# Edge pass of a graph layer: the one-hots of the sums are made after the copies of the sums, and the segment ends are turned in the middle of the products that spread q

## The chip, the core and the metric

The kernel runs on one core of one Trainium2 chip. The metric is device time in microseconds of one execution, and the median of three executions is compared. Five engines work side by side, each through its own list of instructions in order, and they meet only at semaphores: TensorE (PE in the profile, PEld for its weight loads), VectorE (DVE), ScalarE (ACT), GpSimd (POOL) and SyncE (SP), which issues most transfers.

## The reference, cut to what matters

A layer over 6250 nodes of width 256 and 100000 edges sorted by destination: a graph attention with 4 heads of 64, beside it a dense mixer on the same normalised nodes, then a dense mixture of 8 experts. Only the edge part concerns this change:

```python
q = (x @ Wq + bq).reshape(N, H, C); k = ...; v = ...
alpha = jnp.sum(q[dst] * k[src], axis=-1) / jnp.sqrt(jnp.float32(C))
amax = jax.ops.segment_max(alpha, dst, num_segments=N)
a = jnp.exp(alpha - amax[dst])
denom = jax.ops.segment_sum(a, dst, num_segments=N) + 1e-16
wv = jax.ops.segment_sum(a[:, :, None] * v[src], dst, num_segments=N)
out = wv / denom[:, :, None]
```

## The kernel before, in words

Everything but the edge pass is the same in both kernels. The edges stand in slots of 128 (one edge a partition), each slot within one window of 128 destination nodes. Four slots are a **half group**; there are 208 of them (NHF), and the edge pass is one loop over steps i = 0 to 219, written out, in which every engine does its share of several half groups at once. The phase of a step is c = i mod 8, because 8 half groups make a **chunk**, over which the segment maxima are taken. LAG is 11: what is added up in step i is half group i - 11.

What each engine does in step i, in its own order:

- **GpSimd** gathers the rows k and v of the source nodes (`gather`, L839), several half groups ahead.
- **VectorE** makes the one-hots that spread q (L1798), multiplies the gathered k by the spread q (`products`, L1805), sums to scores (`scores`, L1811), multiplies v by its weight (`weigh`, L1859), and adds the sums of a window onto the node (`add_up`, L1873, or L1868 to L1871 at the first half group of a chunk). In phase 0 it also scans the scores of a chunk (L1821, L1825), in phase 1 it joins slot to slot (`carries`, L1832 to L1842), in phase 2 it takes scores less maxima (`differences`, L1848 to L1850), in phase 3 it makes a factor (`open_factor`, L1854).
- **TensorE** does a piece of the dense mixer (`mix`), waits until ScalarE has copied the sums before (`acc_copied`), clears the sums' banks (`clear`, L1335), adds up half group i - 11 with eight matmul records (`gather_up`, L1342), and spreads q for half group i + 2 with four products (`spread_q`, L1330, eight records). In phase 1 it starts the step with the **segment ends** (L1353, L1354): two columns, of `segF` and of `segB`, are turned into rows. In phase 2 it turns the exponentials back (L1382, L1383) before it adds up.
- **ScalarE** makes the **one-hots of the sums** (`sum_keys`, four L948 and one L951, into one of two buffers `keys`), copies the sums of the half group before from the PSUM banks to the nodes (`new_windows`, L968, which signals `acc_copied`), and does its part of the mixer (gelu L942, sqrt L929, copies L919 and L933). In phase 1 it copies the turned ends to a row (L986), in phase 2 it takes the exponentials (L991, L993, after a table load), in phase 3 it spreads the weights into the ring (`spread_weights`, L960).

A step of ScalarE stands in this order: `sum_keys` of half group i - 11, in phase 3 `spread_weights`, `new_windows` of half group i - 12, in phase 1 the ends' copy, in phase 2 the exponentials, then the mixer's part. The copy of sums waits for `agg_ps`, the signal of the last matmul of `gather_up`. The segment ends wait for `acc_copied` too, since they are written into banks that the copy reads, and for `seg_max` from VectorE. The copied ends are waited for by VectorE's `carries` and by TensorE's `clear` in phase 1. `spread_weights` waits for L1383 and for the sums of the half group before, and `weigh` in phase 3 waits for `spread_weights`.

Of the kernel before, what the change touches and what calls it, by code (L numbers as in the profile page):

```python
# [15 lines left out]
P = 128  # L16
# [4 lines left out]
def ds(start, size):  # L21
    return bass.ds(start, size)


def gps_layer_kernel(nc, x, src, dst, etype, edge_emb, Wq, bq, Wk, bk, Wv, bv, Ws, bs,
# [5 lines left out]
    H, C = 4, 64  # L31
# [31 lines left out]
    HG = G // 2  # L63
    NHF = 2 * NGR
# [9 lines left out]
    CH = 8  # L74
    CS = CH * HG
    NCH = NHF // CH
    LAG = CH + 3
# [49 lines left out]
    def dense(c, m):  # L127

        return m * (U // PIECES) + (c - SHIFT) // PIECES, (c - SHIFT) % PIECES
# [9 lines left out]
    with ExitStack() as ctx:  # L139
        def sb(name, shape, dt):  # L140
            return ctx.enter_context(nc.sbuf_tensor(name, shape, dt))
# [3 lines left out]
        def sem(name):  # L145
            if name not in sems:
                sems[name] = ctx.enter_context(nc.semaphore(name))
            return sems[name]
# [3 lines left out]
        ident = sb("ident", [P, P], F32)  # L152
# [77 lines left out]
        def mid(name, shape, dt):  # L230
            return late.enter_context(nc.sbuf_tensor(name, shape, dt))
# [19 lines left out]
        segF = mid("segF", [CS * H, P], F32)  # L251
        segB = mid("segB", [CS * H, P], F32)
# [41 lines left out]
        def bank(i, a=0, b=512):  # L294
            return ps[:, 512 * i + a:512 * i + b]
# [101 lines left out]
        PS_END = [bank(b, AC, AC + CS * H)[0:1, :] for b in (1, 3)]  # L397
# [447 lines left out]
        def _(act):  # L845
# [99 lines left out]
            def sum_keys(j):  # L945
                key = keys[j % 2]
                for g in range(HG):
                    ins = act.activation(key[:, g * P:(g + 1) * P], iota_f[:, :], ACT.Abs, bias=relC[:, ds(j * HG + g, 1)], scale=-1.0)  # L948
                ins.then_inc(sem("far_made"), 1)
                act.wait_ge(sem("far_made"), j + 1)  # L950
                act.activation(key[:, :], key[:, :], ACT.Relu, bias=1.0, scale=-1.0).then_inc(sem("sum_keys"), 1)  # L951
# [18 lines left out]

            def step(i, c, m):
                known = isinstance(i, int)
                if not known or 0 <= i - LAG < NHF:
                    sum_keys(i - LAG)
                if c % CH == 3 and (not known or i >= LAG and i - LAG < NHF):
                    kk = m * (U // CH) + (c - LAG) // CH
                    act.wait_ge(sem("ex_T"), kk + 1)
                    if not known or i > LAG:
                        act.wait_ge(sem("agg_ps"), i - LAG)
                    spread_weights(kk)  # L980
                if not known or i >= LAG + 1:
                    new_windows(i - (LAG + 1))
                if c % CH == 1 and CH < i < CH + 1 + NHF:
                    kk = m * (U // CH) + (c - (CH + 1)) // CH
                    act.wait_ge(sem("ends_T"), kk + 1)
                    act.activation(links_row[:, :].rearrange("p (a x) -> p a x", a=2)[:, :, 1:1 + WL].rearrange("p a (h s) -> p a h s", h=H)[:, :, :, 0:CS],  # L986
                                   PS_ENDS.rearrange("p a (h s) -> p a h s", h=H), ACT.Copy).then_inc(sem("links_in"), 1)
                if c % CH == 2 and (not known or i >= CH + 2 and i - (CH + 2) < NHF):
                    kk = m * (U // CH) + (c - (CH + 2)) // CH
                    act.wait_ge(sem("open_diff"), kk + 1)  # L990
                    act.activation(open_m[:, 0:H], open_m[:, 0:H], ACT.Exp).then_inc(sem("open_ex"), 1)  # L991
                    act.wait_ge(sem("diff_made"), kk + 1)
                    act.activation(segD[:, :], segD[:, :], ACT.Exp).then_inc(sem("ex_made"), 1)  # L993
                g, p = dense(c, m)
                mix(g, p)
# [75 lines left out]
        def _(pe):  # L1071
# [245 lines left out]
            def windows_of(i):  # L1317
                return nc.values_load_multi_w_load_instructions(wrow[0:1, ds(i * HG, HG)], engines=(pe.engine,), min_val=0, max_val=NW - 1,
                                                                skip_runtime_bounds_check_because=IN_RANGE)[1]

            def places_of(j):
                return nc.values_load_multi_w_load_instructions(slot_w[0:1, ds(j * HG + 1, HG - 1)], engines=(pe.engine,), min_val=0, max_val=HG - 1,
                                                                skip_runtime_bounds_check_because=IN_RANGE)[1]

            def spread_q(i, c, win):
                pe.wait_ge(sem("ohT_made"), i + 1)
                if not isinstance(i, int) or i >= 1:
                    pe.wait_ge(sem("prod_made"), i)
                for g in range(HG):
                    last = pe.matmul(ps[:, 2048 + D * g:2048 + D * (g + 1)], ohT[c % 2][:, g * P:(g + 1) * P], nodes[:, ds(win[g] * AC + HG * AC, D)], start=True, stop=True)  # L1330
                last.then_inc(sem("qg_ps"), 1)

# [12 lines left out]
            def step(i, c, m):  # L1345
                known = isinstance(i, int)
                k = lambda d: m * (U // CH) + (c - d) // CH
                if c % CH == 1 and CH < i < CH + 1 + NHF:
                    if i > LAG:
                        pe.wait_ge(sem("acc_copied"), i - LAG)  # L1350
                    pe.wait_ge(sem("seg_max"), k(CH + 1) + 1)
                    pe.sem_inc(sem("begun"), 1)
                    pe.matmul(PS_END[0], segF[:, P - 1:P], ident[0:CS * H, 0:CS * H], start=True, stop=True)  # L1353
                    pe.matmul(PS_END[1], segB[:, 0:1], ident[0:CS * H, 0:CS * H], start=True, stop=True).then_inc(sem("ends_T"), 1)  # L1354
                g, p = dense(c, m)
                mix(g, p)
                place = places_of(i - LAG) if not known or 0 <= i - LAG < NHF else None
                win = windows_of(i + 2) if not known or i + 2 < NHF else None
                if i > LAG:
                    pe.wait_ge(sem("acc_copied"), i - LAG)  # L1360
                if i == LAG:
                    pe.wait_ge(sem("a_made"), 1)
                    pe.wait_ge(sem("pass_zero"), 1)
                if c % CH == 1 and CH < i < CH + 1 + NHF:
                    pe.wait_ge(sem("links_in"), k(CH + 1) + 1)
                if 0 <= i - LAG < NHF:
                    clear(AC if i == LAG else 4)
                if i > LAG:
                    pe.wait_ge(sem("acc_made"), i - LAG)
                if c % CH == 3 and 0 <= i - LAG < NHF:  # L1370
                    pe.wait_ge(sem("open_f"), k(LAG) + 1)
                if c % CH == CH - 1 and i < NHF:
                    pe.wait_ge(sem("alpha_made"), i + 1)
                    if i >= CH:
                        pe.wait_ge(sem("diff_made"), k(0))
                    pe.sem_inc(sem("begun"), 1)
                    pe.transpose(PS_AL[0:CS * H, :], alpha[c // CH % 2][:, :], ident[:, :]).then_inc(sem("al_T"), 1)
                if c % CH == 2 and CH + 2 <= i < CH + 2 + NHF:
                    pe.wait_ge(sem("open_ex"), k(CH + 2) + 1)
                    pe.wait_ge(sem("ex_made"), k(CH + 2) + 1)  # L1380
                    pe.sem_inc(sem("begun"), 1)
                    pe.matmul(PS_OPEN, ones_row[:, :], open_m[:, 0:H], start=True, stop=True).then_inc(sem("open_T"), 1)  # L1382
                    pe.transpose(PS_EX, segD[:, :], ident[0:CS * H, 0:CS * H]).then_inc(sem("ex_T"), 1)  # L1383
                if 0 <= i - LAG < NHF:
                    gather_up(i - LAG, place)
                if c % CH == 1 and CH < i < CH + 1 + NHF:
                    pe.wait_ge(sem("carry_made"), k(CH + 1) + 1)
                    pe.sem_inc(sem("begun"), 1)
                    for a in range(2):
                        last = pe.matmul(PS_CAR[0:CS * H, a:a + 1], carry[:, a * CS * H:(a + 1) * CS * H], ones_row[:, 0:1], start=True, stop=True)  # L1390
                    last.then_inc(sem("carry_T"), 1)
                mix_behind(g, p)
                if win:
                    spread_q(i + 2, c + 2, win)
            spread_q(0, 0, windows_of(0))
            mix_turn(0, TG)
            spread_q(1, 1, windows_of(1))
# [678 lines left out]
```

## Time and profile before

| | |
|---|---|
| median of 3 executions | 2734.81 us (2724.80 to 2739.62) |
| the profiled execution | 2729.24 us, its span 2727.4 us, so 1.84 us lie outside the span |
| mean granted TensorE clock | 0.959 |
| the edge pass with all engines in step | about 520 to 1773 us of the span |

A row of the trace names line, engine, operation, what is written and what is read. Matmul records have a start that was observed and an end that is modelled; a float32 product is two records. A bracket at the end of a row is the idle time of the engine before it and what ended it: "remote" is a signal that the profile can't place, "issue" is a start without any wait that it shows.

### The profile page before, as it was taken

The numbers are of one execution on the slowest core, as the hardware profiler recorded it, in microseconds if no ns is written. First come the engines' busy times: TensorE is split into PE (matmuls) and PEld (weight loads), VectorE is DVE, ScalarE is ACT, GpSimd is POOL, SyncE is SP. The second block draws the span as 40 slices with busy tenths as digits, with TensorE's granted clock in tenths as the row PEclk, the third lists the DMA queues.
The fourth block names the chain that finished last, engine by engine and source line by source line (L and its number), as shares of the span: only waits on it lengthen the run. The fifth ranks groups of instructions, "written<-read, shape, count | busy, mean of one in ns | idle before, by whom it ended". The sixth has DMA issues, their size and how long they took to land.

```text
span 2727.4 us, 40434 instructions
## 1 busy us (share of the span) xinstructions
PE 2429.8 (89%) x13040; PEld 2027.3 (74%) x13040; DVE 2027.6 (74%) x3411; ACT 1357.1 (50%) x2575; POOL 959.0 (35%) x890
## 2 busy tenths in 40 slices
PE   6378995689999989999999999758999999999998
PEld 4257774477777777777777777648888888888898
DVE  6797454588888988888888888756666666666665
ACT  5421110256556665566566565564555555555553
POOL 0240004566676776676677776400000000000000
PEclk9689998899999999999999999979999999999999
DMA  5031456576676676676676676530000000000000
GB/s 159 28 118 33 139 178 197 164 212 200 196 216 205 200 221 187 201 212 201 201 214 203 204 217 196 150 92 9 14 16 16 16 16 16 16 16 14 14 9 12
DMA packets 186670, 336.16 MB, mean 123 GB/s; under 512 B 28104, under 2 KB 125680, under 8 KB 186438
## 3 DMA queue, kind: packets, MB, share of 16 engines
q0 software_dynamic: 67104, 219.09, 27.0%
q1 hardware_dynamic: 119366, 114.51, 13.8%
q8 instruction: 113, 1.85, 0.3%
q14 instruction: 87, 0.71, 0.1%
HBM read 293.82 MB, written 40.48 MB: 123 GB/s over the span
## 4 chain that ended last, share of the span: by engine, by line
PE 57%; DVE 20%; ACT 7%; issue 7%; another core or an unknown queue 6%; DVEq 1%; ACTq 1%; POOL 0%; DMA 0%; SPq 0%; POOLq 0%
PE ps L1451 20%; PE ps L1461 10%; PE ps L1342 6%; PE ps L1196 5%; PE ps L1330 4%; DVE ring L1805 4%; DVE ring L1859 3%; ACT keys L948 2%; ACT nodes L968 2%; DVE rows L1548 2%; PE ps L1275 2%; DVE alpha L1811 2%; PE ps L1109 2%; DVE nodes L1873 1%
## 5 line engine op out<-in xcount | busy, mean ns | idle before, releaser
L839 POOL DMA_INDIRECT ring<-kv_rows,idx x832 | 907.0, 1090 | 658.9 <-issue 255.0
L1451 PE MATMUL ps<-f_split,e_up 128*128 128x512 f32 (+1 forms) x1664 | 502.8, 383 | 7.9 <-DVE e_low L2018 7.5
L1330 PE MATMUL ps<-nodes,ohT 128*128 x1664 | 419.4, 396 | 71.4 <-DVE ring L1805 53.6
L1342 PE MATMUL ps<-ring,keys 128*128 128x260 f32 x1664 | 427.6, 401 | 5.5 <-DVE open_f L1854 2.0
L1330 PEld LDWEIGHTS ps<-nodes,ohT 128*128 128x128 f32 x1664 | 315.4, 196 | 148.7 <-issue 106.6
L1034 ACT ACTIVATE f_more<-ps,e_rest 128x512 f32<-128x512 f32 (+1 forms) x416 | 289.1, 745 | 267.6 <-PE ps L1451 266.9
L1994 DVE TENSOR_TENSOR f_split<-f_more,f_split 128x1024 fp32r<-128x1024 f32 (+1 forms) x208 | 242.0, 1164 | 238.8 <-ACT f_split L1040 235.2
L1451 PEld LDWEIGHTS ps<-f_split,e_up 128*128 128x128 f32 x1664 | 306.3, 190 | 56.0 <-DVE e_low L2018 8.3
L1342 PEld LDWEIGHTS ps<-ring,keys 128*128 128x128 f32 x1664 | 308.9, 196 | 46.9 <-DVE nodes L1873 4.8
L1451 PE MATMUL ps<-f_split,e_low 128*128 128x512 f32 (+1 forms) x832 | 315.9, 380 | 0.0
L1805 DVE TENSOR_TENSOR ring<-ring,ps 128x1024 f32<-128x1024 f32 x208 | 252.2, 1213 | 71.9 <-remote 52.0
L1461 PE MATMUL ps<-e_up,f_split 128*128 128x256 f32 x1568 | 287.6, 284 | 4.0 <-DVE nodes L2010 4.0
L1859 DVE TENSOR_TENSOR ring<-ring 128x1024 f32<-128x1024 f32 x208 | 253.0, 1216 | 18.9 <-ACT ring L960 18.7
L948 ACT ACTIVATE keys<-iota_f,relC 128x128 f32<-128x128 f32 x832 | 263.4, 391 | 0.0
L1461 PEld LDWEIGHTS ps<-e_up,f_split 128*128 128x128 f32 x1568 | 251.6, 192 | 11.2 <-issue 5.0
L1811 DVE TENSOR_REDUCE alpha<-ring 128x16 f32<-128x1024 f32 x208 | 254.1, 1221 | 7.1
L968 ACT ACTIVATE nodes<-ps 128x780 f32 x208 | 170.6, 820 | 177.8 <-remote 72.3
L1461 PE MATMUL ps<-e_low,f_split 128*128 128x256 f32 x784 | 222.3, 284 | 0.0
L1451 PEld LDWEIGHTS ps<-f_split,e_low 128*128 128x128 f32 x832 | 158.1, 190 | 25.8
L1040 ACT ACTIVATE f_split<-f_more 128x1024 fp32r<-128x1024 f32 (+1 forms) x104 | 105.1, 1011 | 131.3 <-PE ps L1451 131.3
L2010 DVE SCALAR_TENSOR_TENSOR nodes<-ps,small,nodes 128x256 f32<-128x256 f32 x392 | 162.6, 476 | 4.1 <-PE ps L1461 4.1
L1275 PE MATMUL ps<-m_T,w_f 128*128 128x256 f32 (+1 forms) x600 | 147.8, 391 | 17.8 <-ACT m_T L933 9.2
(347 smaller groups left out, 3273.2 us busy)
## 6 DMA issues: line engine op xcount, KB each, us to landing
relq<-rel_rows SPq DMA_DIRECT2D x208, 128.0 KB
ring<-kv_rows,idx POOLq DMA_INDIRECT x832
kv_rows<-work SPq DMA_DIRECT2D x49, 256.0 KB, 2.2
xn_rows<-nodes SPq DMA_DIRECT2D x1, 6272.0 KB, 22.3
sx_rows<-work SPq DMA_DIRECT2D x49, 128.0 KB, 1.7
nodes<-in_x_dram SPq DMA_DIRECT2D x4, 1536.0 KB
work<-in_x_dram SPq DMA_DIRECT2D x48, 128.0 KB, 2.3
m_xn<-xn_rows SPq DMA_DIRECT2D x24, 256.0 KB
```

The costliest lines, as they stand in the source:

```text
L839: pool.indirect_dma_start(out=kvh(i)[:, g, 0:2 * D], out_offset=None, in_=kvD, in_offset=bass.IndirectOffsetOnAxis(ap=idx[c // KP][:, s:s ...
L948: ins = act.activation(key[:, g * P:(g + 1) * P], iota_f[:, :], ACT.Abs, bias=relC[:, ds(j * HG + g, 1)], scale=-1.0)
L968: act.activation(nodes[:, ds(base[0] * AC + AC, (HG - 1) * AC)].rearrange("p (s a) -> p s a", s=HG - 1), ps[:, 512:2048].rearrange("p (s a ...
L1034: ins = act.activation(f_whole[l][:, m * QW:m * QW + n * P], bank(2 * l + m, 0, n * P), ACT.Relu, bias=e_sh[l][:, e * NF + m:e * NF + m + ...
L1330: last = pe.matmul(ps[:, 2048 + D * g:2048 + D * (g + 1)], ohT[c % 2][:, g * P:(g + 1) * P], nodes[:, ds(win[g] * AC + HG * AC, D)], start ...
L1342: last = pe.matmul(to, keys[j % 2][:, g * P:(g + 1) * P], kvh(j)[:, g, D:SL], start=(g == 0), stop=False, skip_group_check=True)
L1451: last = pe.matmul(bank(2 * l + m, 0, n * P), e_parts[l][w][:, e, i, m * P:(m + 1) * P], src_[a][:, i * QW:i * QW + n * P], start=(i == 0 ...
L1461: last = pe.matmul(ps[:, 4 * 512 + t * D:4 * 512 + (t + 1) * D], f_h[1][a][:, i * QW + t * P:i * QW + (t + 1) * P], e_parts[2][w][:, e, i, ...
L1805: dve.tensor_tensor(k, k, ps[:, 2048:3072].rearrange("p (g d) -> p g d", g=HG), ALU.mult).then_inc(sem("prod_made"), 1)
L1811: dve.tensor_reduce(alpha[c // CH % 2][:, :].rearrange("p (h s) -> p s h", h=H)[:, c % CH * HG:(c % CH + 1) * HG, :], kvh(i)[:, :, 0:D].re ...
L1859: dve.tensor_tensor(v4, v4, kv[:, :, 2 * D:SL].unsqueeze(3).broadcast_to([P, HG, H, C]), ALU.mult).then_inc(sem("oh2_made"), 1)
L1994: dve.tensor_tensor(lo, whole, up.bitcast(F32), ALU.subtract).then_inc(sem(("h1_lo", "h2_lo")[l]), 1)
```

## The change

Two moves, both in the edge pass. In ScalarE's step `sum_keys` is made for half group i - 10 in place of i - 11, and stands behind `spread_weights`, `new_windows` and the ends' copy, ahead of the exponentials and of the mixer's part. In TensorE's list the segment ends leave the start of the step of phase 1 and go between the second and the third product of `spread_q` in the step of phase 0 before it, with the same waits; at the end of the pass, where nothing is spread any more, they stand alone.

```diff
             def step(i, c, m):
                 known = isinstance(i, int)
-                if not known or 0 <= i - LAG < NHF:
-                    sum_keys(i - LAG)
                 if c % CH == 3 and (not known or i >= LAG and i - LAG < NHF):
                     kk = m * (U // CH) + (c - LAG) // CH
                     act.wait_ge(sem("ex_T"), kk + 1)
...
                     act.activation(links_row[:, :]... , ACT.Copy).then_inc(sem("links_in"), 1)
+                if 0 <= i - (LAG - 1) < NHF:
+                    sum_keys(i - (LAG - 1))
                 if c % CH == 2 and (not known or i >= CH + 2 and i - (CH + 2) < NHF):
...
+            def segment_ends(k, copied):
+                if copied >= 1:
+                    pe.wait_ge(sem("acc_copied"), copied)
+                pe.wait_ge(sem("seg_max"), k + 1)
+                pe.sem_inc(sem("begun"), 1)
+                pe.matmul(PS_END[0], segF[:, P - 1:P], ident[0:CS * H, 0:CS * H], start=True, stop=True)
+                pe.matmul(PS_END[1], segB[:, 0:1], ident[0:CS * H, 0:CS * H], start=True, stop=True).then_inc(sem("ends_T"), 1)
+
             def spread_q(i, c, win):
...
                 for g in range(HG):
+                    if g == HG // 2 and c % CH == 2 and i >= CH + 2:
+                        segment_ends(i // CH - 1, i - 1 - LAG)
                     last = pe.matmul(ps[:, 2048 + D * g:2048 + D * (g + 1)], ohT[c % 2][:, g * P:(g + 1) * P], nodes[:, ds(win[g] * AC + HG * AC, D)], start=True, stop=True)
                 last.then_inc(sem("qg_ps"), 1)
...
             def step(i, c, m):
-                if c % CH == 1 and CH < i < CH + 1 + NHF:
-                    if i > LAG:
-                        pe.wait_ge(sem("acc_copied"), i - LAG)
-                    pe.wait_ge(sem("seg_max"), k(CH + 1) + 1)
-                    pe.sem_inc(sem("begun"), 1)
-                    pe.matmul(PS_END[0], segF[:, P - 1:P], ident[0:CS * H, 0:CS * H], start=True, stop=True)
-                    pe.matmul(PS_END[1], segB[:, 0:1], ident[0:CS * H, 0:CS * H], start=True, stop=True).then_inc(sem("ends_T"), 1)
...
                 if win:
                     spread_q(i + 2, c + 2, win)
+                elif c % CH == 0 and i == NHF:
+                    segment_ends(NCH - 1, i + 1 - LAG)
```

## Rows read from the trace of the kernel before

**Rows 1.** The page, part 1: busy time, share of span, instructions.

```profile
PE 2429.8 (89%) x13040; PEld 2027.3 (74%) x13040; DVE 2027.6 (74%) x3411; ACT 1357.1 (50%) x2575; POOL 959.0 (35%) x890
```

**Rows 2.** Busy time by stretch: PE, PEld, DVE, ACT, POOL, clock, DMA.

```profile
520.00:1773.00 1253.00, 1144.47 (x5605) 925.60 (x5604) 1076.36 (x1677) 744.37 (x1640) 851.91 (x775) 0.98 0.68 201
...
1316.90:1324.00 7.10, 7.04 (x27) 5.61 (x28) 4.76 (x8) 6.42 (x14) 4.34 (x5) 0.76 0.95 269
```

**Rows 3.** Line 1353 alone: durations (min, median, max, ns), first and last start.

```profile
L1353 PE MATMUL ps<-ident,segF x52: 269/270/417, 520.5 to 1773.0; 128*1 128x128 f32 x52
```

**Rows 4.** Waits of TensorE, 520 to 1800: total us, times, longest.

```profile
PE ps L1335 <- ACT nodes L968: 28.4, 36, 3.2
...
PE ps L1353 <- ACT nodes L968: 13.7, 8, 2.9
PE ps L1382 <- DVE nodes L1873: 12.1, 8, 2.8
```

**Rows 5.** Waits of VectorE, 520 to 1800, same columns.

```profile
DVE row_box L1832 <- ACT row_box L986: 25.9, 16, 4.2
...
DVE ring L1859 <- ACT ring L960: 18.7, 7, 4.7
```

**Rows 6.** Page, part 5: busy, mean ns, then idle before, of the copies.

```profile
L968 ACT ACTIVATE nodes<-ps 128x780 f32 x208 | 170.6, 820 | 177.8 <-remote 72.3
```

**Rows 7.** Timeline of TensorE, 1265 to 1320.

```profile
1269.39 0.23 PE L1335 MATMUL ps<-zeros 128*128 128x4 bf16 x3 [0.61 <-ACT nodes L968]
...
1275.12 2.00 PE L1342 MATMUL ps<-ring,keys 128*128 128x260 f32 x8
...
1288.10 0.35 PE L1382 MATMUL ps<-row_box,ones_row 1*128 1x4 f32 x2
...
1316.96 3.28 PE L1275 MATMUL ps<-m_T,w_f 128*128 128x256 f32 x8 [2.06 <-ACT m_T L933]
```

**Rows 8.** Timeline of ScalarE, 1265 to 1320.

```profile
1266.56 1.27 ACT L948 ACTIVATE keys<-iota_f,relC 128x128 f32<-128x128 f32 x4
...
1268.52 0.82 ACT L968 ACTIVATE nodes<-ps 128x780 f32 x1
...
1278.40 0.82 ACT L968 ACTIVATE nodes<-ps 128x780 f32 x1 [0.50 <-PE ps L1342]
...
1284.60 0.82 ACT L968 ACTIVATE nodes<-ps 128x780 f32 x1
...
1286.85 0.29 ACT L993 ACTIVATE segD<-segD 128x128 f32<-128x128 f32 x1
...
1290.92 0.40 ACT L960 ACTIVATE ring<-ps 128x16 f32<-128x16 f32 x3 [1.94 <-PE ps L1342]
```

**Rows 9.** Timeline of TensorE, 1366 to 1382.

```profile
1373.39 0.23 PE L1335 MATMUL ps<-zeros 128*128 128x4 bf16 x3 [0.97 <-ACT nodes L968]
1373.80 2.02 PE L1342 MATMUL ps<-ring,keys 128*128 128x260 f32 x8 [0.17 <-DVE nodes L1873]
1375.85 1.99 PE L1330 MATMUL ps<-nodes,ohT 128*128 x8
1377.76 0.38 PE L1353 MATMUL ps<-ident,segF 128*1 128x128 f32 x2
```

**Rows 10.** Timeline of ScalarE, 1366 to 1382.

```profile
1375.95 0.82 ACT L968 ACTIVATE nodes<-ps 128x780 f32 x1
```

**Rows 11.** Timeline of VectorE, 1366 to 1382.

```profile
1378.87 0.42 DVE L1832 TENSOR_TENSOR_SCAN row_box<-tab_box,row_box 1x132 f32<-1x132 f32 x1 [0.51 <-ACT row_box L986]
```

**Rows 12.** Timeline of VectorE, 1265 to 1320.

```profile
1287.47 0.48 DVE L1873 SCALAR_TENSOR_TENSOR nodes<-nodes,follows,ps 128x260 f32 x1
...
1291.63 1.25 DVE L1859 TENSOR_TENSOR ring<-ring 128x1024 f32<-128x1024 f32 x1
```

**Rows 13.** Timeline of ScalarE, 1222 to 1242.

```profile
1234.36 0.82 ACT L968 ACTIVATE nodes<-ps 128x780 f32 x1 [1.82 <-remote]
...
1236.60 0.29 ACT L993 ACTIVATE segD<-segD 128x128 f32<-128x128 f32 x1
```

## The prediction

> **What bounds the kernel now.** I read the page first: TensorE is busy for 89% of the span and VectorE for 74% [rows 1], which says nothing yet of the edge pass. There I took the stretch with every engine in step: in 1253 us TensorE is busy 1144 and VectorE 1076, at a granted clock of 0.98 [rows 2]. Both run near full, each waits for the other, and ScalarE (744) has room. The segment ends come once a chunk, as two records each: 52 records from 520.5 to 1773.0 are 26 times, 25 rounds, 50.1 us a round [rows 3]. A round holds TensorE for 45.8 us, so all that TensorE loses in one is 4.3 us. Whatever this change gives must come from those 4.3 us, 109 us in all.
>
> Then the waits, by who ends them. TensorE's largest is `clear`, 28.4 us for ScalarE's copy of the sums; the segment ends wait 13.7 us for that copy too; L1382 waits 12.1 us for VectorE's `add_up` [rows 4]. VectorE loses 25.9 us before `carries` to the copied ends and 18.7 us before `weigh` to `spread_weights` [rows 5]. So ScalarE's copies are what the change should bring forward. The reader has to ask one thing more: why is a copy late? ScalarE itself sat idle for 177.8 us before its 208 copies [rows 6]. A copy that waited for the sums gains nothing from a shorter list ahead of it.
>
> **Part 1: one-hots behind the copies, where they stood in the way.** In phase 7 ScalarE ends its mixer part and makes a set of one-hots from 1266.56; the copy follows without a seam at 1268.52, so a set takes 1.96 us; the copy runs 0.82 us, and `clear` starts 0.05 us behind it, at 1269.39, after a wait of 0.61 [rows 7, 8]. With the set made a step earlier the copy comes up to 1.96 us sooner, and the 0.61 us go. I went through all of TensorE's waits before `clear`: in 17 of those before 1773 us ScalarE had worked up to within 30 ns of the copy, from 0.10 to 0.62 us, that of 1269.39 [rows 7] one of the longest; they sum to 5.4 us. In the rest ScalarE was idle before the copy. Gain: 5.4 us; the bounds are nothing (the next wait takes over) and 28.4 us (every one of them goes).
>
> **Part 2: the segment ends in the middle of the products.** The two matmuls cost what they cost before. What moves is the wait. In an undisturbed round the sums are ready at 1375.82 (1373.80 plus 2.02), the copy runs from 1375.95 to 1376.77, the four products start at 1375.85 and the ends at 1377.76 [rows 9, 10]: the copy is done 1 us before the ends come up, so the products cover it. After the change only half of the products, some 0.9 us, stands before the wait. The copy's signal comes 0.95 us after the sums, and products start up to 0.2 us before the modelled end of the sums, so TensorE stands still for 0.1 to 0.4 us; I take 0.3 in 17 rounds, 5 us. Behind the waiting instruction stand the last two products, the mixer's first layer and the next sums. In the 8 rounds in which the ends wait already [rows 4], the half of the products that used to run during the wait now runs after it: 0.87 us each, 7 us. Together a loss of 12 us (bounds: 0, if TensorE is not the limit there, and 25 times 0.9, 22 us).
>
> The ends come earlier in undisturbed rounds: the ends could start near 1376.9 in place of 1377.76. VectorE waited 0.51 us for them there [rows 11], so it gets `carries` up to 0.5 us sooner. That matters where VectorE's `add_up` decides L1382 and TensorE has no work: I count 4 rounds, a gain of 2 us (bounds 0 and 12, 0.5 in each round).
>
> **Part 3: the exponentials.** This is where the moved work gets in the way. Before, phase 2 on ScalarE is copy, table load, exponentials, and the one-hots came behind, in the idle time ahead of `spread_weights` (1.94 us [rows 8]). Now they stand between copy and table load. In the round shown the copy starts at 1284.60 directly behind a set of one-hots, and the exponentials end at 1287.14 [rows 8]. The sums it copies were ready 0.8 us before the copy by their modelled end, and a prompt copy follows 0.13 us behind the sums (as at 1375.95), so without one-hots ahead it can start some 0.66 us earlier; with one-hots behind, the exponentials come 1.96 - 0.66 = 1.3 us later, at 1288.4. L1382 waits for them and for `add_up`, which ended at 1287.95, and started at 1288.10 [rows 7, 12], 0.15 us behind it: with the same 0.15 it would now start 0.45 us later. Where the copy itself waited for a late signal, nothing is won ahead of it, and the full 1.96 counts: copy at 1234.36 after 1.82 us of waiting, exponentials until 1236.89 [rows 13], half a microsecond ahead of L1382. That costs about 1.5 us. I count 8 such rounds, 4 in which VectorE is later anyway, 13 like the first: 12 + 6 = 18 us. Behind L1382 stand the sums of phase 2, then `spread_weights` at 1290.92 and `weigh` at 1291.63, where the weights stand at 1291.32, 0.3 us ahead [rows 8, 12]: 21 rounds by 0.3 give 6 back. Loss: 12 us (bounds 0 and 25 times 1.96, 49 us).
>
> Elsewhere the moved one-hots have cover: behind the copy in phases 4 to 6 ScalarE is idle, and the two buffers are safe in any order since the copy ahead waits for the sums that read the older one. No transfer is added or moved.
>
> **Part 4: late signals.** TensorE's signals don't all come when the modelled end says. At 1275.12 the sums end at 1277.12, yet ScalarE, idle before it, started the copy at 1278.40, 1.28 us after [rows 7, 8]; in the other round, where TensorE had paused 0.97 us just before the sums, it took 0.13 us [rows 9, 10]. Of ScalarE's 177.8 us of waiting the largest part, 72.3, ends with a signal that the profile can't place [rows 6]. Going through the copies I find the late ones in stretches in which TensorE has not paused, and prompt ones behind a pause. This decides the sum, because parts 2 and 3 put a pause into every round where 17 had none. The waits that hang on it are those of L1382 (12.1 us) and of `weigh` (18.7) [rows 4, 5], 30.8 us; no row tells how long a pause must be. I take half, a gain of 15.4 us; bounds 0 and 30.8.
>
> The Trainium skill speaks to this: its page "Perfetto Trace Analysis", section "Tensor Engine Instruction (MATMUL, LD_WEIGHTS)", says that the end of a matmul in the profile is an estimate and that the signal goes out only when PSUM has acknowledged the writes. The 1.28 us agree in direction; by the page alone part 4 would have no sign, and the sum without it would be +16.6 us, 2751 for a median.
>
> **The sum.** -5.4 + 12 - 2 + 12 - 15.4 = +1.2 us on the profiled execution's 2729.2, 2730.4. The median of the runs shown lies 5.6 us above that execution, so the forecast for a median is 2736. Half a per cent, 13.7 us, is about what a measurement of this kernel can tell from no change.
>
> **The rivals.** *Every pause sets the signals right (faster).* If a pause of 0.3 us is enough, all 30.8 us of part 4 come back and part 3's delay falls into waiting that is there anyway: -5.4 + 12 - 2 - 30.8 = -26 us, 2709. For it: the prompt copy behind a pause [rows 9, 10]. Against: that pause was 0.97 us, three times the new one.
>
> *The exponentials set the pace (slower).* If signals stay as late as they are and the 1.3 to 1.96 us pass on, less what `weigh` spares, 1.2 on average: -5.4 + 12 - 2 + 25 times 1.2 = +35 us, 2769; with half of it, 2752. Place: between copy and table load in phase 2. It decides once the exponentials end later than `add_up` plus the 0.3 us that `weigh` has to spare. For it: the copy, load and exponentials run without a gap [rows 8, 13]. Against: TensorE is short of time elsewhere in the round, and a delay here may be caught up.
>
> *Nothing but copies counts (faster).* All of the 28.4 and 13.7 us go: 2693. Against it is ScalarE's own idle time [rows 6].
>
> *The clock (slower).* After a pause of 2.06 us eight matmul records took 3.28 us [rows 7], where eight others take 1.99 [rows 9], 1.3 us more; the granted clock of that stretch is 0.76 [rows 2], so for about half of it TensorE ran at the lower of its two levels, 1.2 for 2.4 GHz. If the new pause adds such a drop in every second round, 12 by 1.3 us, the time is 2736 + 16 = 2752. Against: the new pause is 0.3 us, or one that was there. The Trainium skill's page "Perfetto Trace Analysis", section "Matmul Optimizations", asks that matmuls run back to back in batches because the engine's power follows its use; breaking the batch of four products goes against it. The row at 1316.96 agrees for a long pause, and no row shows it for a short one.
>
> **How the numbers follow.** The forecast, losses and gains within 0.5%: 0.44. Signals set right 0.25, copies alone 0.04: faster 0.29. Exponentials 0.22, clock 0.05: slower 0.27. The likeliest case alone spans 2722 to 2749; the range for 8 in 10 reaches to the middle of the rivals on both sides, 2705 to 2767.
>
> **What the changed profile would show.** Part 1: `clear` in phase 7 without a wait; ScalarE's copy there directly behind L933. Part 2: L1353 between two halves of L1330, with idle time before it in every round, and `carries` 0.5 us nearer to the sums. Part 3: the exponentials some 4.5 us behind the sums of phase 1, and L1382 waiting for ScalarE, which it seldom did. Part 4: fewer copies marked "remote", and less waiting before `weigh`. The prediction is wrong if L1382 shows no new wait for ScalarE, or if the late signals go or stay altogether.

## The result and the profile after

The changed kernel takes 2752.05 us (median of 20 runs, 2736.69 to 2762.26) against 2736.18 for the kernel before in the same runs (20 runs): a ratio of 1.0056, 95% interval 1.0038 to 1.0073, so 16 us slower. The forecast of 2736 stood for no change, with a chance of 0.44; what came is a loss of just over half a per cent, which had 0.27. The time lies inside the stated range and outside that of the likeliest case, 2722 to 2749.

The profiled execution of the change took 2757.39 us, 28.2 more than that of before (2729.24). The first is a slow one among the runs of the change and the second a quick one among those of before, so the traces differ by more than the medians do. Nearly all of it lies in the edge pass. The view of one line gives the durations of the sums (min, median, max in ns) and their first and last start, first before, then after:

```profile
L1342 PE MATMUL ps<-ring,keys x1664: 382/382/781, 533.8 to 1812.8; 128*128 128x260 f32 x185
```

```profile
L1352 PE MATMUL ps<-ring,keys x1664: 382/383/802, 536.8 to 1842.5; 128*128 128x260 f32 x185
```

From the first sums to the last it is 1279.0 before and 1305.7 after, 26.7 us more. In that stretch the groups of TensorE's instructions by line (busy us, mean ns, then idle time ahead of them and what ended it) read so, before and after:

```profile
L1342 PE MATMUL ps<-ring,keys 128*128 128x260 f32 x1663 | 427.4, 401 | 5.5 <-DVE open_f L1854 2.0 <-DVE nodes L1873 1.7 <-DVE nodes L1871 1.2
L1330 PE MATMUL ps<-nodes,ohT 128*128 x1560 | 385.2, 390 | 23.9 <-DVE ring L1805 13.3 <-issue 9.0
L1275 PE MATMUL ps<-m_T,w_f 128*128 128x256 f32 (+1 forms) x576 | 139.9, 387 | 14.7 <-ACT m_T L933 9.2 <-issue 4.0 <-ACT m_gT L942 1.5
L1335 PE MATMUL ps<-zeros 128*128 128x4 bf16 (+1 forms) x623 | 46.1, 167 | 37.5 <-ACT nodes L968 32.5 <-issue 3.7 <-ACT row_box L986 0.6
L1353 PE MATMUL ps<-ident,segF 128*1 128x128 f32 x50 | 9.5, 270 | 14.2 <-ACT nodes L968 13.7
L1382 PE MATMUL ps<-row_box,ones_row 1*128 1x4 f32 x50 | 9.4, 255 | 21.8 <-DVE nodes L1873 12.1 <-issue 5.5 <-ACT segD L993 3.9
```

```profile
L1352 PE MATMUL ps<-ring,keys 128*128 128x260 f32 x1663 | 447.1, 415 | 5.4 <-DVE open_f L1859 1.9 <-DVE nodes L1876 1.2 <-DVE nodes L1878 1.0
L1340 PE MATMUL ps<-nodes,ohT 128*128 x1560 | 398.5, 397 | 13.7 <-DVE ring L1810 6.9 <-issue 6.6
L1275 PE MATMUL ps<-m_T,w_f 128*128 128x256 f32 (+1 forms) x576 | 136.3, 380 | 3.1 <-ACT m_T L933 1.8 <-issue 1.1 <-ACT m_gT L942 0.2
L1345 PE MATMUL ps<-zeros 128*128 128x4 bf16 (+1 forms) x623 | 46.1, 167 | 31.8 <-ACT nodes L968 29.0 <-issue 2.2 <-ACT row_box L984 0.6
L1385 PE MATMUL ps<-row_box,ones_row 1*128 1x4 f32 x50 | 10.2, 272 | 61.0 <-ACT segD L993 47.9 <-DVE nodes L1878 6.7 <-issue 6.4
L1330 PE MATMUL ps<-ident,segF 128*1 128x128 f32 x50 | 10.0, 282 | 14.5 <-ACT nodes L968 11.1 <-issue 3.4
```

One number has changed its size: in front of L1385, which was L1382, TensorE now stands idle for 61.0 us, not 21.8, and what ends 47.9 of it is ScalarE's exponentials (`segD`, L993), which ended 3.9 before. The other waits are the same or smaller: the segment ends as before (14.5 for 14.2), `clear`, the products and the mixer's first layer L1275 together some 27 us less. And the sums and products take longer though they are the same instructions: 447.1 for 427.4, 398.5 for 385.2.

The waits by who ends them (total us, times, longest; a choice of lines) are to be read against [rows 4, 5]: `clear` waits 19.8 for the copies where it waited 28.4, and VectorE before `weigh` 45.6 where it waited 18.7.

```profile
ACT nodes L968 <- remote: 126.4, 46, 4.4
PE ps L1385 <- ACT segD L993: 47.9, 17, 3.7
DVE ring L1864 <- ACT ring L960: 45.6, 21, 3.5
PE ps L1345 <- ACT nodes L968: 19.8, 35, 1.4
DVE row_box L1837 <- ACT row_box L984: 18.4, 10, 8.6
...
PE ps L1330 <- issue: 3.4, 12, 0.7
```

Now one round of the usual kind in the timeline, first ScalarE, then VectorE, then TensorE:

```profile
1244.56 0.82 ACT L968 ACTIVATE nodes<-ps 128x780 f32 x1 [2.19 <-remote]
1245.28 1.26 ACT L948 ACTIVATE keys<-iota_f,relC 128x128 f32<-128x128 f32 x4
1246.58 0.63 ACT L951 ACTIVATE keys<-keys 128x512 f32<-128x512 f32 x1
1247.22 1.28 ACT L991 ACT_TABLE_LOAD   x1
...
1248.63 0.29 ACT L993 ACTIVATE segD<-segD 128x128 f32<-128x128 f32 x1
```

```profile
1246.97 0.48 DVE L1878 SCALAR_TENSOR_TENSOR nodes<-nodes,follows,ps 128x260 f32 x1
```

```profile
1235.55 0.38 PE L1330 MATMUL ps<-ident,segF 128*1 128x128 f32 x2 [0.24 <-issue]
...
1238.85 2.00 PE L1352 MATMUL ps<-ring,keys 128*128 128x260 f32 x8
...
1249.21 0.55 PE L1385 MATMUL ps<-row_box,ones_row 1*128 1x4 f32 x2 [3.54 <-ACT segD L993]
...
1249.96 3.67 PE L1352 MATMUL ps<-ring,keys 128*128 128x260 f32 x8
```

The copy starts at 1244.56, with ScalarE idle before it: it waited for the sums' signal, which came 3.7 us behind their modelled end of 1240.85. Then the one-hots take their 1.94 us, then come the table load and the exponentials, until 1248.92. VectorE's adds were done at 1247.45, 1.5 us earlier. TensorE starts 0.29 us behind the exponentials, after 3.54 us without work, and the eight records of sums that follow take 3.67 us in place of 2.00. The view by stretch (PE, PEld, DVE, ACT, POOL busy, granted clock, DMA share, GB/s) says why:

```profile
1234.00:1245.70 11.70, 11.02 (x57) 8.47 (x55) 7.79 (x16) 4.97 (x12) 7.56 (x8) 1.00 0.73 223
1245.70:1249.20 3.50, 0.00 (x0) 0.02 (x1) 3.46 (x6) 3.16 (x7) 2.81 (x3) 0.77 0.42 114
1249.20:1253.60 4.40, 4.39 (x12) 3.61 (x13) 1.78 (x2) 0.00 (x0) 0.94 (x1) 0.50 0.58 180
```

The clock is at 1.00 up to the pause and falls while TensorE is idle (0.77 in the mean of the pause), and the first 4.4 us of work run at 0.50, its lower level of 1.2 GHz. A round with a prompt signal looks different, on ScalarE and on TensorE:

```profile
677.76 0.82 ACT L968 ACTIVATE nodes<-ps 128x780 f32 x1 [1.18 <-PE ps L1352]
...
681.83 0.29 ACT L993 ACTIVATE segD<-segD 128x128 f32<-128x128 f32 x1
```

```profile
675.63 2.00 PE L1352 MATMUL ps<-ring,keys 128*128 128x260 f32 x8
...
682.37 0.35 PE L1385 MATMUL ps<-row_box,ones_row 1*128 1x4 f32 x2 [0.51 <-ACT segD L993]
...
682.82 1.92 PE L1352 MATMUL ps<-ring,keys 128*128 128x260 f32 x8
```

Here the copy follows the sums (end 677.63) by 0.13 us, the wait is 0.51, and the next sums take 1.92 us. I count in the timeline, over 25 rounds: sums of phase 2 that take over 2.3 us, 6 before and 18 after.

### The profile page after: what moved, and what is told of

It reads as the page before. It is cut to its first block, busy times and chain, and to the rows that moved or that the text cites. A ratio compares the mean times of both kernels' runs of the same rounds, so it can differ in the third digit from the quotient of the medians.

```text
span 2755.7 us, 40434 instructions
## 1 busy us (share of the span) xinstructions
PE 2449.1 (89%) x13040; PEld 2050.0 (74%) x13040; DVE 2029.8 (74%) x3411; ACT 1351.2 (49%) x2575; POOL 973.9 (35%) x890
## 4 chain that ended last, share of the span: by engine, by line
PE 63%; DVE 13%; ACT 9%; another core or an unknown queue 7%; issue 6%; DVEq 1%; ACTq 0%; DMA 0%; SPq 0%
PE ps L1456 19%; PE ps L1466 10%; PE ps L1352 10%; PE ps L1340 6%; PE ps L1196 5%; ACT nodes L968 3%; PE ps L1275 2%; ACT keys L948 2%; DVE ring L1810 2%; DVE rows L1553 2%; PE ps L1109 2%; DVE ring L1864 1%; ACT keys L951 1%; PE ps L1116 1%
## 5 line engine op out<-in xcount | busy, mean ns | idle before, releaser
L839 POOL DMA_INDIRECT ring<-kv_rows,idx x832 | 921.9, 1108 | 668.5 <-DMA kv_rows<-work 247.8
L1340 PE MATMUL ps<-nodes,ohT 128*128 x1664 | 437.1, 406 | 56.8 <-issue 40.0
L1352 PE MATMUL ps<-ring,keys 128*128 128x260 f32 x1664 | 447.4, 415 | 5.4 <-DVE open_f L1859 1.9
L1340 PEld LDWEIGHTS ps<-nodes,ohT 128*128 128x128 f32 x1664 | 325.1, 202 | 134.1 <-issue 87.2
L1352 PEld LDWEIGHTS ps<-ring,keys 128*128 128x128 f32 x1664 | 322.6, 204 | 51.4 <-DVE nodes L1878 3.2
L1456 PEld LDWEIGHTS ps<-f_split,e_low 128*128 128x128 f32 x832 | 157.9, 190 | 25.8
L1553 DVE TENSOR_TENSOR rows<-work,rows 128x1568 bf16<-128x1568 bf16 (+1 forms) x160 | 144.4, 951 | 23.5 <-PE ps L1109 22.8
```

Of the source, the lines that this page charges most:

```text
L839: pool.indirect_dma_start(out=kvh(i)[:, g, 0:2 * D], out_offset=None, in_=kvD, in_offset=bass.IndirectOffsetOnAxis(ap=idx[c // KP][:, s:s ...
L1352: last = pe.matmul(to, keys[j % 2][:, g * P:(g + 1) * P], kvh(j)[:, g, D:SL], start=(g == 0), stop=False, skip_group_check=True)
L1456: last = pe.matmul(bank(2 * l + m, 0, n * P), e_parts[l][w][:, e, i, m * P:(m + 1) * P], src_[a][:, i * QW:i * QW + n * P], start=(i == 0 ...
```

## The experiments

The first four runs shared one chip, on which before had a median of 2751.1 us; the next four another (2736.2), the last four a third (2737.1). Each ratio is to before on its own chip; between chips the ratios can be compared only with care, as two runs of one version will show. The whole change did not run on the first and the third of them. Theory A: the exponentials of phase 2, now behind the one-hots, set the pace. Rival B: the pause between the products of phase 0 costs, through the clock. Rival C: what is won in one place is owed in another, through late signals. Later, K: the lowered clock behind the pause is a part of the price; W: only the wait counts.

**One-hots alone.** TensorE as before, ScalarE as in the change:

```
-                if not known or 0 <= i - LAG < NHF:
-                    sum_keys(i - LAG)
...
+                if 0 <= i - (LAG - 1) < NHF:
+                    sum_keys(i - (LAG - 1))
```

> The one-hots of the sums stand behind the copies in every step, as in the change; the segment ends stay where they were. Theory A (the exponentials of phase 2, delayed behind the one-hots, set the pace): as slow as the whole change, 0.3 to 0.9% above before, with some 55 to 65 us of TensorE's waiting in front of L1382. Rival B (the pause put between the products of phase 0 costs, through the clock): no slower than before, 0.996 to 1.002, since the pause is gone. Rival C (TensorE's late signals: what is won in one place is owed in another): within 0.3% of before.

Measured 1.0075 (1.0047 to 1.0104). A's range of time holds, B and C are out. TensorE was idle 49.5 us ahead of L1382, less than the 55 to 65 that A had named.

**Segment ends alone.** The other half of the diff, ScalarE as before:

```
                 for g in range(HG):
+                    if g == HG // 2 and c % CH == 2 and i >= CH + 2:
+                        segment_ends(i // CH - 1, i - 1 - LAG)
...
-                if c % CH == 1 and CH < i < CH + 1 + NHF:
...
```

> The segment ends stand between the products, as in the change; the one-hots stay where they were. Theory A: within 0.3% of before, since the exponentials stand where they stood. Rival B: 0.4 to 0.9% slower, the whole of the loss. Rival C: within 0.3%.

Measured 0.9981 (0.9954 to 1.0008): no loss from this half, as A and C had it, and B is out. The view of one line shows the ends' waits, 21.4 us in 24 rounds; most last 0.9 us, three times what the prediction took:

```profile
L1330 PE MATMUL ps<-ident,segF x52: 269/270/418, 520.7 to 1782.6; 128*1 128x128 f32 x52
its engine sat idle before it (us, times) until:
  ACT nodes L968: 12.1, 12
  issue: 9.3, 12
```

**Phase 2 alone.** The kernel before, with one set of one-hots in eight moved ahead of the exponentials:

```
-                if not known or 0 <= i - LAG < NHF:
+                if c % CH != 3 and 0 <= i - LAG < NHF:
                     sum_keys(i - LAG)
...
+                if c % CH == 2 and 0 <= i - (LAG - 1) < NHF:
+                    sum_keys(i - (LAG - 1))
                 if c % CH == 2 and (not known or i >= CH + 2 and i - (CH + 2) < NHF):
```

> The kernel before, but in phase 2 alone the one-hots are made ahead of the exponentials, as in the change; all other phases and the segment ends are as before. Theory A: slower than the change, since nothing is won in phase 7: 2760 to 2780, 1.008 to 1.016. Rival B: within 0.3% of before. Rival C: slower by about half of that, 1.003 to 1.007.

Measured 1.0130 (1.0088 to 1.0172), 36 us, as A said, and out of the ranges of B and C: more than the whole change loses, by an eighth of the moved sets. Its waits ahead of L1384 (the former L1382) and of the mixer's first layer:

```profile
PE ps L1277 <- ACT m_T L933: 42.3, 20, 2.4
PE ps L1384 <- ACT segD L995: 34.4, 16, 3.5
```

**The change without phase 2's part.**

```
-                if 0 <= i - (LAG - 1) < NHF:
+                if c % CH != 2 and 0 <= i - (LAG - 1) < NHF:
                     sum_keys(i - (LAG - 1))
...
                     act.activation(segD[:, :], segD[:, :], ACT.Exp).then_inc(sem("ex_made"), 1)
+                if c % CH == 2 and 0 <= i - (LAG - 1) < NHF:
+                    sum_keys(i - (LAG - 1))
```

> The whole change, but in phase 2 alone the one-hots stand behind the exponentials (and still ahead of the mixer part). Theory A: the 39 us that L1385 waits more than L1382 did go, and what phase 7 won stays: 2705 to 2725, 0.989 to 0.996 of before. Rival B: as slow as the change, 1.003 to 1.008. Rival C: back to before, within 0.3%, because the gain of phase 7 is owed elsewhere.

Measured 1.0014 (0.9988 to 1.0040). The loss of the one-hots alone on the same chip (1.0075) is gone, but the gain that A had promised, 0.989 to 0.996, did not come; as it stood this spoke for C. All four runs on this chip had 14 to 20 pauses of over 1 us in front of the mixer's first layer, which the two edits could not all have caused. So both kernels and this version went to other chips.

> The whole change with the exponentials of phase 2 ahead of the one-hots, once more, on another chip. Theory A: 5 to 15 us under the change, 0.998 to 1.003 of before. If the pauses in front of the mixer's first layer in phase 7 (16 in its first profile, 1 to 3 in two profiles of the change, 6 and 7 in two of before) belong to this order of work, 12 or more of them are there again (rival C: a pause that is taken from phase 2 comes back in phase 7); if they belonged to that chip, 3 to 7, and the time is under before by 0.3% or more.

Measured 0.9963 (0.9940 to 0.9986), a little under A's range, with 5 such pauses: by this one profile they came with the first chip, not with this order of work, and C is out. Ahead of L1387, its L1382, TensorE waits 25.8 us in all, and ScalarE hardly counts:

```profile
L1387 PE MATMUL ps<-row_box,ones_row x52: 239/248/350, 528.1 to 1779.9; 1*128 1x4 f32 x52
its engine sat idle before it (us, times) until:
  DVE nodes L1880: 18.1, 11
  issue: 5.8, 3
  ACT segD L993: 1.8, 1
```

So this version is under the change's two ratios (1.0056, 1.0064) on both chips, though those were taken on others and the interval of its first run reaches up to theirs; before it beats on one, and can't be told from it on the other.

**Before and the change again.**

> The kernel before, unchanged, for a second profile of it on the chip of these runs. Every theory: 1.000 within 0.3%. Of its profile: if the pauses in front of L1275 in phase 7 (7 in the first profile of before, 17 to 20 in the runs of the one-hots alone and of phase 2 alone) belong to the edits, it shows 7 or so again; if they come and go by themselves, it may show any number.

Measured 0.9987 (0.9966 to 1.0007), with 6 pauses in phase 7.

> The whole change, unchanged, on the chip of these runs. Theory A (the exponentials' delay sets the pace of phase 2): 1.003 to 1.008, and L1385 again waits about 60 us. If the loss hung on one chip or one execution: within 0.3% of before.

Measured 1.0064 (1.0041 to 1.0087). The lines that matter, of before's and of the change's second profile:

```profile
L1275 PE MATMUL ps<-m_T,w_f 128*128 128x256 f32 (+1 forms) x576 | 138.6, 384 | 11.9 <-ACT m_T L933 8.3 <-issue 3.6
...
L1382 PE MATMUL ps<-row_box,ones_row 1*128 1x4 f32 x50 | 9.9, 267 | 28.8 <-DVE nodes L1873 14.4 <-ACT segD L993 14.1
```

```profile
L1275 PE MATMUL ps<-m_T,w_f 128*128 128x256 f32 (+1 forms) x576 | 139.2, 386 | 3.7 <-ACT m_T L933 2.3 <-issue 1.3
...
L1385 PE MATMUL ps<-row_box,ones_row 1*128 1x4 f32 x50 | 10.6, 280 | 58.3 <-ACT segD L993 45.1 <-DVE nodes L1878 8.8 <-issue 4.4
```

Both differences are there again: 29.5 us more ahead of L1385, 8 us less ahead of L1275. Slow sums of phase 2: 9 before, 16 in the change. This profile of before is the slowest of its 12 runs, so the second pair of profiles lies closer together (2748.70 and 2760.30 us) than the medians do.

**Half the dose.** Before, with two of the four comparisons ahead of the exponentials (the other two and the last step stay, by an edit that is not shown):

```
...
+                if c % CH == 2 and 0 <= i - (LAG - 1) < NHF:
+                    j = i - (LAG - 1)
+                    for g in range(2):
+                        act.activation(keys[j % 2][:, g * P:(g + 1) * P], iota_f[:, :], ACT.Abs, bias=relC[:, ds(j * HG + g, 1)], scale=-1.0)
```

> The kernel before, but in phase 2 two of the four comparisons of a set of one-hots (0.65 us) stand ahead of the exponentials; the rest of the set stays where it was. By the slack that the prediction counted (0.8 us in 13 rounds, none in some 8): 0 to 5 us, within 0.2% of before. Rival (the price is in proportion, 36 us for 1.96 us in the run of phase 2 alone): 12 us, 1.003 to 1.006.

Measured 1.0029 (1.0002 to 1.0056), 8 us. It lies between both expectations and decides nothing; the interval only just leaves out a delay of 0.65 us that is quite free.

**Products to fill the pause.** They stand between the waits for the adds and for the exponentials; results unused:

```
+                    if g >= 1 and tiles_of(g):
+                        pe.wait_ge(sem("gelu"), g * NM)
+                        for f in range(6):
+                            pe.matmul(bank(6, 0, D), ident[:, :], w_f2[:, f, :], start=True, stop=True, skip_group_check=True)
                     pe.wait_ge(sem("open_ex"), k(CH + 2) + 1)
```

> The whole change, and in phase 2 TensorE makes six products of constants (128x128 by 128x256, some 1.5 us, results unused) between its wait for the adds and its wait for the exponentials, so that it stands idle for about 1.8 us and then 0.3 instead of 3.5 in one stretch. Theory K (the lowered clock behind the pause is a part of the price: the sums of phase 2 took over 2.3 us in 18 of 25 rounds, against 6 before, 22 us more): the sums of phase 2 are back at 2.0 us in most rounds, 10 to 20 us less than the change, 0.997 to 1.002 of before. Rival W (only the wait counts): as slow as the change or up to 5 us slower, 1.004 to 1.009.

Measured 1.0143 (1.0116 to 1.0171), outside both. My size was wrong: each product is two matmul records, so six held TensorE some 2.8 us a round, past the exponentials. The slow sums had gone all the same (2 of 25). Hence half of it, `range(3)`, in the change, in before and in the kernel with the ends alone:

> The whole change with three products of constants (six records, some 1.4 us) in phase 2 between TensorE's wait for the adds and its wait for the exponentials; the run with six of them held TensorE 2.8 us, 1.3 us past the exponentials, and so couldn't tell. Theory K (the lowered clock behind the pause is a part of the price of the change): the sums of phase 2 are slow in fewer than 6 rounds, and the time is 8 to 20 us under the change, 0.999 to 1.003 of before. Rival W (only the wait counts): 1.004 to 1.008 as the change.

Measured 1.0030 (1.0007 to 1.0053), with 3 slow sums. The ratio lies at the upper edge of K's range and below W's, some 0.3% under the change's two; but those come from other chips, and all three intervals overlap, so the slow sums are shown to go and the time is not. A round of it on TensorE:

```profile
1234.48 2.00 PE L1352 MATMUL ps<-ring,keys 128*128 128x260 f32 x8
...
1240.58 1.54 PE L1385 MATMUL ps<-w_f,ident 128*128 128x256 f32 x6
1242.05 0.38 PE L1389 MATMUL ps<-row_box,ones_row 1*128 1x4 f32 x2
...
1242.53 1.92 PE L1352 MATMUL ps<-ring,keys 128*128 128x260 f32 x8
```

The products run where TensorE stood, L1389 follows them without a wait (in all rounds together it waits 6.0 us), and the sums behind take 1.92.

> The kernel before with the same three products. Its pause there is shorter (22 to 29 us in 25 rounds) and its sums of phase 2 were slow in 6 to 9 rounds. Theory K: the slow sums go (10 us), the products cost 1.4 us in the rounds without a pause (about half, 15 us): 0.999 to 1.004. Rival W: 20 to 35 us slower, 1.007 to 1.013.

Measured 1.0008 (0.9984 to 1.0033), as K said; W is out. The products' group in that run:

```profile
L1382 PE MATMUL ps<-w_f,ident 128*128 128x256 f32 x138 | 36.9, 405 | 13.1 <-DVE nodes L1877 12.9
```

So 36.9 us of added work cost some 2 us (0.0008 of 2737; -4 to +9 by the interval).

> The segment ends between the products, the one-hots where they were, and the three products of constants in phase 2. The ends alone were 0.998 (0.995 to 1.001). Theory K: 0.996 to 1.002. Rival W: 1.004 to 1.010.

Measured 1.0032 (1.0010 to 1.0055), between both and above the 0.9981 without them. The ends alone had only 2 slow sums, so there was little to win. The two ratios were taken on different chips, but as they stand the products that cost before 0.1% cost this kernel 0.5%, some 14 us, which neither K nor W explains. That the products help the change alone, which has the long pause, fits these runs and is not shown by them.

## Why the prediction was right or wrong

**The rival that happened** is the one that it called "the exponentials set the pace", with its place (between copy and table load in phase 2) and its sign; half of its price gave 2752, which is the time measured. The forecast gave it 0.22 and preferred a sum of +1.2 us. The step that failed is part 4, and part 3 was mis-sized beside it. Of the two signs of being wrong that it named, the first did not come (L1382 does wait for ScalarE), the second did: the late signals stayed altogether.

**Part 4, the late signals given back (-15.4): failed.** The pauses that were to set the signals right are there, in 12 rounds where it expected 17: 3.4 us in all (issue, in the list of waits after), the 0.3 each that part 2 took, as at 1235.55. They set nothing right: in the round shown the sums that follow were signalled 3.7 us late, there is more idle time before copies that the profile calls remote (126.4 us against 72.3 [rows 6]), and `weigh` waits longer. Copies of the sums of phase 1 that start over 0.9 us behind the sums' modelled end number 10 and 16 in the two profiles of before, 18 and 14 in the two of the change. Some of these stand right behind other work of ScalarE, which hides when the signal came; with ScalarE idle just ahead they are 7 and 5 before, 18 and 13 in the change. The run of the ends alone has the pause and no other part of the change, and there 13 are late with ScalarE idle, 22 in all. What makes a signal late stays open. The sum without part 4 was given as +16.6 us, 2751; that this meets the 2752 measured is luck, since its terms do not hold, as the next parts show. That the signal comes behind an estimated end, as the Trainium skill's "Perfetto Trace Analysis" says under "Tensor Engine Instruction (MATMUL, LD_WEIGHTS)", agrees with this round; how far behind is only in the trace, 0.13 us at 677.63 and 3.7 at 1240.85.

**Part 3, the exponentials (+12): right in kind, too small.** In a round with a prompt signal it was exact: L1382 started 4.30 us behind the sums' modelled end before, now 682.37 less 677.63, 4.74; the 0.44 us are the 0.45 that it worked out. But it counted 8 rounds in which the copy waits for a late signal, so that the whole 1.96 us pass on; in the change there are 18 and 13 by the count just given, and in 13 and 12 rounds the exponentials end over 1.2 us behind VectorE's adds, as at 1248.92 (1.5). The wait in front of L1385 grew by 39.2 us in one pair of profiles and 29.5 in the other. In time, phase 2 alone cost 36 us; the one-hots alone lie 17 us (1.0075 less 1.0014) above the change without phase 2's part on the same chip (the two differ in the segment ends as well), and the change lies 25 to 28 us above that version's second run, which was on another chip. So in place of the 12 us the runs give something between 17 and 36. Nor did `weigh` give 6 back: it waits longer itself, 45.6 for 18.7 us.

**The clock** had a rival of its own, in the wrong place. It was looked for behind the new pause of 0.3 us in phase 0; run with that pause alone, mostly 0.9 us long, the kernel had 2 slow sums of phase 2, a granted clock of 0.99 from the first sums to the last (before 0.98, the change 0.95), and lost nothing, so in this kernel the batch of products could be broken without cost. The clock fell behind the pause of 3.5 us in front of L1385. The rule of the Trainium skill's page "Perfetto Trace Analysis", section "Matmul Optimizations", which asks for matmuls back to back, agrees with the row there and not with the run of the ends alone. The extra time there is 1.67 us in the slowest sets of sums (3.67 less 2.00); over the sums of phase 2 in all rounds it adds up to 20 us more than before in the first pair of profiles and 8 in the second. From the first sums to the last TensorE's busy time rose by 16.2 us in the first pair and not at all in the second, and the half filler's 0.3% is not clear of noise. So the clock's share of the loss stays open: one pair of profiles allows more than half of it, the other nothing.

**Part 2, the segment ends (+12 - 2): over-sized.** The pause came as described, but the ends alone measured -13 to +2 us, with 21.4 us of waiting ahead of the ends. What was counted as TensorE's loss was, by that run, time that it had. In the change the idle time ahead of the ends is the same 14 us as before in the first pair of profiles, but 21.9 for 6.3 in the second, and `carries` waits 18.4 us for the links where it waited 25.9 [rows 5], then 24.2 for 22.2: neither keeps its sign.

**Part 1 (-5.4): right in place and nearly in size for its own wait**, which fell by 8.6 us (28.4 to 19.8; second pair 29.9 to 19.1). In phase 7, where it looked for the gain, I count 15 waits ahead of `clear` of 8.3 us in all before and 2 of 1.9 in the change. Not foreseen was the wait of the mixer's first layer in phase 7: 14.7 and 11.9 us before, 3.1 and 3.7 in the change. It comes back to 14.0 where the exponentials stand first again on the third chip, which would tie it to the pause in phase 2; but the one-hots alone and phase 2 alone have that pause and waits of 35.0 and 42.8 us there as well, and before with the three products has 3.9 without the pause. What sets it stays open.

What stays open: 36 us for phase 2 alone, -5 for the ends, -10 to +4 for the change without phase 2 don't add up to the 16 of the whole. The pauses of phase 7 (20 in the run of phase 2 alone, 1 in the change) are a likely place, and the chips another: the first one had such pauses in every version that ran there, before was not profiled on it, and the 36 and the -5 us are from it alone.

## What to carry to other kernels

When work is moved ahead "into idle time", ask of every consumer on that engine not how long the engine is idle, but whether the idle time lies before or behind the thing that starts the next chain: here the engine had 178 us of idle time before its copies, and most of it ended with the signal that the copy itself waits for. Work put behind that signal, in front of a short operation that the limiting engine waits for, is paid for: of the 1.94 us moved here 0.44 in the round shown with a prompt signal, and some 1.6 in the one with a late signal (4.65 us from the copy's start to L1385, where it was 3.03 in before's round at 1234.36). The wait that it makes can lower that engine's clock on top. For this kernel: move the set in seven phases of eight and leave the one in front of the exponentials, which gained 0.4% on one chip and nothing that can be told on the other.

## What the runs showed of the hardware that was not expected

Work added to TensorE can be nearly free: in the kernel before, 36.9 us of products in front of a wait cost 2 us of time. TensorE's idle time from the first sums to the last was 100.4 us with them, 119.6 and 127.3 without, and the slow sums of phase 2 were 3 in place of 6 and 9. It is no rule: the same products in the kernel with the ends alone went with 1.0032 in place of 0.9981. In a stretch of 3.5 us without work the granted clock had fallen to a mean of 0.77, and the next 4.4 us ran at 0.50. And the same order of work had 16 pauses of over 1 us ahead of one instruction on one chip and 5 on another, with a ratio to before of 1.0014 there and 0.9963 here: a difference of half a per cent between versions is not settled on one chip.
